# Moving the ranks of a list and the first part of its scatter to earlier stages of a graph network kernel

### Which function is being tuned?

```python
edge_index = jnp.stack([src, dst])
h = relu(layernorm(x)); x = x + L0(h)   # s, r = adj; segment_sum(xt[s], r)
h = relu(layernorm(x)); x = x + L1(h)   # attention: softmax over dst, then 25 spike steps per node
h = relu(layernorm(x)); x = x + L2(h)   # typed edges, both directions:
#   aggA = segment_sum(xs * m, dst);  aggB = segment_sum(xd * m, src)
h = relu(layernorm(x)); x = x + L3(h)   # two weighted convolutions
return x
```

### What was edited?

- Counting, starts and ranks run beside walk l0 instead of g1. One bucket is handled every second chunk: 26 iterations of four chunks count, 25 rank (50 buckets; the last two are empty). The scratch arrays move from H to EX, the two products of the starts from banks 6 and 7 to banks 2 and 3.
- The small DMAs of the list's chunk table are issued ahead of the table of L1, and the table is built at the end of `places`, inside walk l0, instead of after walk gb.
- GpSimd scatters the first 96 tiles between walk l0 and walk g1, and the other 736 after walk g1.
- The scatter is written out, 832 instructions with constant addresses that read PLACE and REC themselves. The loop, the two copies per batch and their buffers are gone.

```diff
     assert NB % SLOTS == 1
     BUCKETS = NIT
     assert NB <= BUCKETS - 2
-    COUNTS, RANKS = BUCKETS // RING, BUCKETS // 2
-    assert COUNTS * RING == BUCKETS and RANKS * 2 == BUCKETS and COUNTS + RANKS < NIT
     BATCH = 16
...
         R16 = H[0:RP, 4 * RK * P:5 * RK * P].bitcast(I16)
-        SAME, BEFORE, PLACEF, BUCKET = (H[:, 2880 + k * NT:2880 + (k + 1) * NT] for k in range(4))
-        RANGEF_SRC = H[0:1, 4 * RK * P:4 * RK * P + 4 * NCH]
+        SAME, BEFORE, PLACEF, BUCKET = (EX[:, k * NT:(k + 1) * NT] for k in range(4))
+        RANGEF_SRC = H[0:1, 0:4 * NCH]
...
+            sp.wait_ge(s_pair_src, 1)
+            with nc.allow_non_contiguous_dma(reason="two words per chunk"):
+                sp.dma_start(range_dram[1].rearrange("(j p) t -> p j t", p=RP),
+                             SMALL[0:RP, 52:56].rearrange("p (j t) -> p j t", t=2)).then_inc(s_range_src, 16)
+                sp.wait_ge(s_range_src, 16)
+                for k in range(2):
+                    sp.dma_start(RANGEF_SRC[0:1, k * NCH:(k + 1) * NCH],
+                                 range_dram[1][:, k:k + 1].rearrange("c o -> o c")).then_inc(s_range_src, 16)
+
...
-            sp.wait_ge(placed, 1)
-            sp.wait_ge(s_pair_src, 1)
-            with nc.allow_non_contiguous_dma(reason="two words per chunk"):
-                sp.dma_start(range_dram[1].rearrange("(j p) t -> p j t", p=RP),
-                             SMALL[0:RP, 52:56].rearrange("p (j t) -> p j t", t=2)).then_inc(s_range_src, 16)
-                sp.wait_ge(s_range_src, 16)
-                for k in range(2):
-                    sp.dma_start(RANGEF_SRC[0:1, k * NCH:(k + 1) * NCH],
-                                 range_dram[1][:, k:k + 1].rearrange("c o -> o c")).then_inc(s_range_src, 16)
-
 
...
             walk("l0", row_tabs[0], D)
+            def scatter(tiles):
+
+                for t in tiles:
+                    turn, k = divmod(t // BATCH, 2)
+                    if t % BATCH == 0 and turn:
+                        pool.wait_ge(listed[k], turn * (16 * BATCH))
+                    pool.indirect_dma_start(out=list_dram,
+                                            out_offset=bass.IndirectOffsetOnAxis(ap=PLACE[:, t:t + 1], axis=0),
+                                            in_=REC[:, 2 * t:2 * t + 2], in_offset=None).then_inc(listed[k], 16)
+
+            pool.wait_ge(placed, 1)
+            scatter(range(EARLY))
             pool.wait_ge(s_stored, 16 * (NG + 1))
             walk("g1", gat_tab, XW)
-
-            def list_batch(i, k):
-
-                if not isinstance(i, int):
-                    hold(pool, listed[k], i * (16 * BATCH))
-                now, rec = k * BATCH, k * 2 * BATCH
-                pool.tensor_copy(PLACE_NOW[:, now:now + BATCH],
-                                 PLACE[:, bass.ds((2 * i + k) * BATCH, BATCH)]).then_inc(batch_copied, 1)
-                pool.tensor_copy(REC_NOW[:, rec:rec + 2 * BATCH],
-                                 REC[:, bass.ds((2 * i + k) * (2 * BATCH), 2 * BATCH)]).then_inc(batch_copied, 1)
-                hold(pool, batch_copied, 4 * i + (2 * k + 2))
-                for t in range(BATCH):
-                    pool.indirect_dma_start(out=list_dram,
-                                            out_offset=bass.IndirectOffsetOnAxis(
-                                                ap=PLACE_NOW[:, now + t:now + t + 1], axis=0),
-                                            in_=REC_NOW[:, rec + 2 * t:rec + 2 * t + 2],
-                                            in_offset=None).then_inc(listed[k], 16)
-
-            pool.wait_ge(placed, 1)
-            for k in range(2):
-                list_batch(0, k)
-            with pool.Fori(1, NT // (2 * BATCH)) as i:
-                for k in range(2):
-                    list_batch(i, k)
+            scatter(range(EARLY, NT))
 
             for k in range(SLOTS):
                 pool.wait_ge(typed_stored[k], 16 * (NG * len(range(k, GB, SLOTS)) + 1))
...
                 pe.wait_ge(totals_ready, 1)
-                mm(bank(6)[:, 0:BUCKETS], LOWER[:, :], TOTALS, start=True, stop=True)
-                mm(bank(7)[:, 0:BUCKETS], ONE[:, :].to_broadcast([P, P]), TOTALS,
+                mm(bank(2)[:, 0:BUCKETS], LOWER[:, :], TOTALS, start=True, stop=True)
+                mm(bank(3)[:, 0:BUCKETS], ONE[:, :].to_broadcast([P, P]), TOTALS,
                    start=True, stop=True).then_inc(offsets_ready, 1)
 
             aggregate("l0", lambda i, u: hold(pe, weight_kept, RING * i + (u + 1)),
-                      lambda u, t: G3[:, u * CT + t, 0:D + 1])
+                      lambda u, t: G3[:, u * CT + t, 0:D + 1], parts=((NIT // 2, None, bucket_starts), (NIT // 2, None, None)))
             dense_groups("l1", W1X[:, :])
 
             AW = NP3 * HEADS
...
-            with pe.Fori(0, COUNTS) as i:
+            with pe.Fori(0, NIT) as i:
                 for u in range(RING):
                     spread_chunk(RING * i + u, u)
-            bucket_starts()
-            with pe.Fori(0, NIT - COUNTS) as j:
-                for u in range(RING):
-                    spread_chunk(RING * (j + COUNTS) + u, u)
 
             pe.wait_ge(z_made, 1)
             for h in range(HEADS):
...
-            aggregate("l0", lambda b: ACC[:, bass.ds(b * XW, D + 1)], D + 1)
+            step(v.tensor_copy(SAME.bitcast(I32), SRCF[:, :]))
+            step(v.tensor_single_scalar(BEFORE.bitcast(I32), SAME.bitcast(I32), 7, ALU.logical_shift_right))
+            step(v.tensor_copy(BUCKET, BEFORE.bitcast(I32)))
+            step(v.memset(ONES, 1.0))
+
+            def bucket(j, u):
+                return 2 * j + u // 2
+
+            def same_bucket(k):
+                return v.tensor_scalar(SAME, BUCKET, KCOL[:, bass.ds(k, 1)], None, ALU.is_equal)
+
+            def count(j, u):
+
+                if u % 2 == 0:
+                    k = bucket(j, u)
+                    hold(dve, counted, 2 * k + 1)
+                    same_bucket(k).then_inc(counted, 1)
+                    hold(dve, counted, 2 * k + 2)
...
+            def bucket_starts():
...
+                step(v.tensor_copy(ALLS, bank(3)[:, 0:BUCKETS]))
...
+            def rank(j, u):
...
+            def places():
+
+                dve.wait_ge(ranked, 4 * (BUCKETS - 2) + 1)
+                step(v.tensor_copy(SAME.bitcast(I32), PLACEF))
+                step(v.tensor_single_scalar(BEFORE.bitcast(I32), SAME.bitcast(I32), 7, ALU.logical_shift_right))
+                step(v.tensor_copy(BUCKET, BEFORE.bitcast(I32)))
+                stt(PLACEF, BUCKET, -float(P), PLACEF, ALU.mult, ALU.add)
+                stt(PLACEF, PLACEF, float(NT), BUCKET, ALU.mult, ALU.add)
+                step(v.tensor_copy(PLACE[:, :], PLACEF))
+                dve.sem_inc(placed, 1)
+                dve.wait_ge(s_range_src, 48)
+                chunk_table(RANGEF_SRC, RANGES_SRC)
+
+            dve.sem_inc(counted, 1)
+            aggregate("l0", lambda b: ACC[:, bass.ds(b * XW, D + 1)], D + 1,
+                      parts=((NIT // 2, count, bucket_starts), (NIT // 2 - 1, rank, places)))
...
-                        a_dst(c, u)
-                        hold(dve, wk.gathered[u], 16 * CT * (i + 1))
-                        v.tensor_copy(z_chunk(c), G3[:, u * CT:(u + 1) * CT, D:XW]).then_inc(a_src_kept, 1)
-                        hold(dve, a_src_kept, c + 1)
-                        hold(dve, kept[u], 16 * (i + 1))
-                        dve.nop(nofuse=True).then_inc(wk.free, 1)
-                        if beside:
-                            beside(j, u)
-
-            dve.sem_inc(counted, 1)
-            beside_scores(COUNTS, 0, count)
-            bucket_starts()
-            beside_scores(RANKS, COUNTS, rank)
-            places()
-            beside_scores(NIT - COUNTS - RANKS, COUNTS + RANKS, None)
+            with dve.Fori(0, NIT) as i:
+                for u in range(RING):
+                    c = RING * i + u
+                    a_dst(c, u)
+                    hold(dve, wk.gathered[u], 16 * CT * (i + 1))
+                    v.tensor_copy(z_chunk(c), G3[:, u * CT:(u + 1) * CT, D:XW]).then_inc(a_src_kept, 1)
+                    hold(dve, a_src_kept, c + 1)
+                    hold(dve, kept[u], 16 * (i + 1))
+                    dve.nop(nofuse=True).then_inc(wk.free, 1)
             dve.wait_ge(scored, NCH + 2)
             more, before, first = blocks(NCH - 1)
             hold(dve, more_scored, 2 * (before + more) + 2)
...
 
-            dve.wait_ge(s_range_src, 48)
-            chunk_table(RANGEF_SRC, RANGES_SRC)
```

More of the change, by code:

```diff
@@ L95, in program @@
     assert NB <= BUCKETS - 2
-    COUNTS, RANKS = BUCKETS // RING, BUCKETS // 2
-    assert COUNTS * RING == BUCKETS and RANKS * 2 == BUCKETS and COUNTS + RANKS < NIT
     BATCH = 16
+    EARLY = 6 * BATCH
     assert NT % (2 * BATCH) == 0
@@ L146, in program @@
         PLACE = sb("PLACE", [P, NT], I32)
-        PLACE_NOW = sb("PLACE_NOW", [P, 2 * BATCH], I32)
-        REC_NOW = sb("REC_NOW", [P, 2 * 2 * BATCH])
```

(60 more changed lines are left out.)

### What does the profiler show before the change?

One profiled execution on the slowest core, in us unless ns is written; L12 is line 12 of the kernel. 1 busy time (PEld: TensorE's weight loads), 2 busy tenths in 40 slices (PEclk: granted clock), 3 DMA queues, 4 the chain that ended last, 5 costly groups with the idle time before them and its releaser, 6 DMA issues.

```text
span 8356.4 us, 104362 instructions
## 1 busy us (share of the span) xinstructions
PE 3546.7 (42%) x14814; PEld 2895.5 (35%) x14815; DVE 3231.1 (39%) x6965; ACT 1354.5 (16%) x3103; POOL 5935.1 (71%) x5941
## 2 busy tenths in 40 slices
PE   1344443000002665334555554445444555454553
PEld 1244442000002555002444444444444444344442
DVE  4322225454414556993222222222243333433335
ACT  1000002433331111772000000000010000200001
POOL 0577773777777777877777777777757777477774
PEclk7555555555555666556555555555555555555555
DMA  1111111544453332002222221111121221122211
GB/s 39 52 51 51 51 51 43 133 120 116 116 131 82 84 84 71 1 1 86 64 64 63 63 58 51 51 51 51 49 55 52 52 52 52 48 52 52 52 52 47
DMA packets 335244, 521.32 MB, mean 62 GB/s; under 512 B 121172, under 2 KB 187560, under 8 KB 335200
## 3 DMA queue, kind: packets, MB, share of 16 engines
q0 software_dynamic: 186368, 330.08, 16.6%
q1 hardware_dynamic: 148831, 190.78, 7.6%
HBM read 421.31 MB, written 99.13 MB: 62 GB/s over the span
## 4 chain that ended last, share of the span: by engine, by line
POOL 29%; issue 26%; PE 19%; DVE 11%; DMA 8%; DVEq 5%; ACT 1%; SPq 1%; POOLq 0%; ACTq 0%
PE PS L728 18%; POOL GATHERED L604 17%; POOL list_dram L629 12%; DVE OH L1328 3%; DMA GATHERED<-gat_tab,IDX 2%; DVEq L309 2%; DVE OH L1322 2%; DMA GATHERED<-row_tab,IDX 1%; DMA gat_rows<-GATHERED 1%; DVE SM L1143 1%; DVE T L1133 1%; DMA GATHERED<-typed_tab,IDX 1%; DVEq L314 1%; DMA ROWI<-dst_rows 1%; DVE T L1344 1%
## 5 line engine op out<-in xcount | busy, mean ns | idle before, releaser
L728 PE MATMUL PS<-GATHERED,OH 128*128 128x128 f32 (+1 forms) x10240 | 2597.5, 435 | 2753.5 <-issue 986.7
L728 PEld LDWEIGHTS PS<-GATHERED,OH 128*128 128x128 f32 x10240 | 2253.7, 324 | 3156.5 <-issue 1351.3
L604 POOL DMA_INDIRECT GATHERED<-row_tab,IDX x2496 | 2387.7, 957 | 1156.7 <-issue 1120.4
L629 POOL DMA_INDIRECT list_dram<-REC_NOW,PLACE_NOW x832 | 1003.0, 1205 | 288.3 <-issue 249.9
L604 POOL DMA_INDIRECT GATHERED<-gat_tab,IDX x832 | 871.4, 1047 | 376.1 <-issue 215.3
L604 POOL DMA_INDIRECT GATHERED<-typed_b_tab,IDX x832 | 822.0, 988 | 261.3 <-issue 231.9
L604 POOL DMA_INDIRECT GATHERED<-typed_tab,IDX x832 | 812.5, 977 | 253.5 <-issue 240.4
L1328 DVE TENSOR_SCALAR OH<-IOTA,DSTF,WF 128x128 f32 x2048 | 584.0, 360 | 378.7 <-issue 353.7
L1344 DVE TENSOR_TENSOR X<-X,PS 128x128 f32 x512 | 147.1, 287 | 1298.4 <-PE PS L728 1297.8
L728 PE MATMUL PS<-T,OH 128*128 128x132 f32 x2048 | 434.2, 386 | 254.0 <-DVE OH L1322 92.4
L1344 DVE TENSOR_TENSOR T<-T,PS 128x128 f32 x512 | 146.5, 286 | 1013.3 <-PE PS L728 1012.2
(11 more groups left out here) (265 smaller groups left out, 3178.9 us busy)
## 6 DMA issues: line engine op xcount, KB each, us to landing
gat_rows<-GATHERED SPq DMA_DIRECT2D x208, 264.0 KB, 2.1
GATHERED<-gat_rows SPq DMA_DIRECT2D x208, 264.0 KB
GATHERED<-row_tab,IDX POOLq DMA_INDIRECT x2496, 2.5
ROWI<-dst_rows SPq DMA_DIRECT2D x208, 128.0 KB
GATHERED<-gat_tab,IDX POOLq DMA_INDIRECT x832
list_dram<-REC_NOW,PLACE_NOW POOLq DMA_INDIRECT x832
GATHERED<-typed_tab,IDX POOLq DMA_INDIRECT x832, 2.5
GATHERED<-typed_b_tab,IDX POOLq DMA_INDIRECT x832, 2.5
```

The lines of the kernel that those rows point to most:

```text
L604: pool.indirect_dma_start(out=rows, out_offset=None, in_=table, in_offset=bass.IndirectOffsetOnAxis(ap=IDX[:, k:k + 1], axis=0),).then_inc ...
L629: pool.indirect_dma_start(out=list_dram, out_offset=bass.IndirectOffsetOnAxis(ap=PLACE_NOW[:, now + t:now + t + 1], axis=0), in_=REC_NOW[: ...
L728: last = mm(bank(p)[:, 0:r.shape[1]], onehot(p, t), r, start=(t == 0), stop=(t == CT - 1))
```

### What were the times without the change?

| what | us |
|---|---|
| median of 3 runs | 8350.83 (8348.89 to 8359.62) |
| profiled execution, its time | 8358.13 |
| profiled execution, its span | 8356.4 |
| PE busy | 3546.7 (42%) |
| DVE busy | 3231.1 (39%) |
| ACT busy | 1354.5 (16%) |
| POOL (GpSimd) busy | 5935.1 (71%) |

### What was predicted before the run?

It took POOL to bound walks l0 and g1, and summed +80 - 83 + 33 + 5 - 3 - 30 + 12 to about +15 us over 8351, forecasting 8368 us, range 8325 to 8405.

### Did it help?

About level: a run takes 0.38% more time than it did.

The changed kernel takes 8386.38 us (median, 8376.98 to 8396.55) against 8355.17 us of the kernel before in the same comparison: ratio 1.0038, 95% interval 1.0027 to 1.0049. The profiled execution took 8390.03 us and has a span of 8388.5 us, 32.1 us more than before.

A forecast was written before the change was run, and what follows sets the result against it.

The forecast's parts named there:

- the ranks cost walk l0 about what they save in g1: Walks l0 and g1: moving the ranks takes some 83 us out of g1 and puts 75 to 80 us into l0.
- The 5 us allowed at the end of walk l0: End of walk l0: its last chunks may lose 5 us to the places.
- the early scatters overrun the gap by about 33 us: Gap between l0 and g1: 96 scatters take 150 to 155 us against POOL's 120.56 us wait; g1 starts about 33 us late.
- only 30 us of the shorter scatter count: Before walk l2: the scatter saves near 190 us and leaves the path, but only the removed 30 us wait counts.
- 12 come back: Start of walk l2: about 12 of the 30 us are given back, as first gathers meet two long VectorE additions.
- the delay of the chain up to the typed table: Chain to the typed table: moves by about +33 us, less 3 us for the chunk table.
- The 3 us for the chunk table: Chain to the typed table: the chunk table takes 3 us off its delay.

### Why was the prediction right, and where it was short?

The kernel became 31 us slower (8386.4 us against 8355.2), mainly for two reasons. First, the spike steps, which the change does not touch, became 25.8 us longer (436.7 us against 410.9): the change moved VectorE's code, and since then at least five instruction packets of 8192 bytes are moved in each pass of their loop, where none were in the 300 us looked at before. Second, the 96 early scatters delayed walk g1 by 30.0 us. In the profiled executions, against these 55.8 us stand 29.7 us of a wait that is gone and 13.6 us that the two walks l0 and g1 gained together; 19.4 us came back in walk l2 and behind it. The prediction had the early scatters and not the spike steps: it forecast 8368 us.

**The cause of the long spike steps is the place of the code.** In the changed kernel VectorE pauses for 4.33 to 4.62 us at each of the six borders between groups of nodes, and 26 instruction packets of 8192 bytes are moved in 300 us of these steps; before, VectorE was idle there for 0.14 us, and no packet was moved. Waits that are already met move the code and compute nothing. With 154 of them at the start of VectorE's program the loop stood at its former place, and the pauses vanished (410.6 us); with 256 they stayed (436.9 us). In the kernel before, 102 of them brought fetches and pauses of 2.2 us (426.3 us). With 154 of them put behind walk l0 the changed kernel took 8368.3 us, 18 us less. The loop has 358 instructions. It is fetched or not by its place alone: from number 1294 on, in five kernels, no packet was moved at its borders, and from 1140 and 1396 on three were at each. What makes one start differ from another was not shown.

**That the ranks cost walk l0 about what they save in g1** was right. The forecast was +80 and -83 us, and +75.2 and -88.8 were measured. Beside the ranks POOL issued 314 gathers in 460 us where 358 had been, in the walk that it bounds. The 5 us allowed at the end of walk l0, for turning the ranks into places, did not appear: the first scatter followed the last gather after 0.30 us.

**That the early scatters overrun the gap by about 33 us** was right; it was 30.0 us. Ninety-six scatters took 150 us where POOL had waited for 120.6. Four of them lasted 6.42 to 7.41 us instead of 0.96, each beside a 6.69 us operation of VectorE on two operands. With the early scatter left out the kernel took 8355.9 us instead of 8382.7, both with 154 met waits at the start. Beside a reduction of one operand, for 6.68 us at 1447.96 us, the scatters took 0.96 to 0.97 us.

**That only 30 us of the shorter scatter count, and that 12 come back,** was right. The wait before walk l2 fell from 30.8 to 1.1 us and walk l2 grew by 12.7 us. Of these 11 stand in its first two gathers, which meet VectorE's two long additions and take 6.50 and 6.40 us where 0.94 is usual. With the written-out scatter alone in the kernel before, the time was 8338.6 us against 8353.4, 15 us less. The size of the wait was chance in part: in the profiled execution of the kernel before, a single scatter took 35.93 us, 35 more than its neighbours.

**The step that failed** was the delay of the chain up to the typed table, the table that walk l2 gathers from: +33 us, less 3. It moved by 42.4 us (3871.25 to 3913.70 us). The gap and the two walks alone would have moved it by about 17 us. The other 25.8 us are those of the spike steps, which the sum put at nothing because the change does not touch them. So the forecast was near by luck. The ranks, the places and the gap came out some 18 us cheaper than it said (-13.6 us instead of -3, 0 instead of 5, 30 instead of 33), which hid most of the missing term, and it stayed 18 us short. Its own terms add up to 14 us, where the 8368 us stand for 17. That the changed kernel with its loop at the former place took the same 8368 us does not bear out the sum either: in that execution the stage of walk gb was 13 us longer than in the kernel before. The 3 us for the chunk table cannot be seen: the stage that it left became 2.0 us longer. The walks behind l2 were also taken as given; they took 6.7 us more, 4.9 of them in walk l2b, and the cause of that was not looked for.

What is not settled is why the place of the code also moves walk l0 by 15 us (1155.0 and 1155.2 us in two kernels with 154 waits at the start, 1139.2 to 1140.9 in three without them or with 256). Code fetches are not it: from 850 to 1380 us, beside the ranks, no instruction packet is moved in the changed kernel, nor with the 154 waits (the DMA view has q0 alone, with 11504 and 11169 packets). What differs is that a gather takes longer in the mean there, 1209 ns instead of 1164 from 860 to 1320 us.

The spread of walk gb, on the other hand, goes with TensorE's granted clock. From 2680 to 3300 us it was 0.65 to 0.67 in three of the eight profiled executions, and the stage took 763.6 to 765.6 us; at 0.63 and 0.64 it took 770.3 and 770.4 us, and at 0.62, in three, 775.8 to 778.1 us. Kernels with the same VectorE code from walk g1 on stand at both ends. What sets the clock was not looked for.

### What carries over to other kernels?

Work that is moved from one stage to another may cost there nearly what it had cost: POOL bounds both walks here, and the ranks made l0 75.2 us longer and g1 88.8 us shorter. Whether work fits into a gap in which an engine waits has to be counted with the durations that it has beside what runs in the gap: 96 scatters at 1.26 us fill 121 us, and here they took 150. Take each part of such a change alone; here the written-out scatter gained 15 us, the early scatter cost 27, and the two hid each other. When an untouched loop, here of 358 instructions, gets slower and the profile says "issue" at its back edge (the jump from its end to its start), look at the instruction queue in the DMA view and at how many instructions the change added or removed ahead of the loop. And when an experiment undoes one cost, compare every stage and not only the one that it aims at: here the moved code gave back 26 us in one stage and took 14 in another.

### What did the runs show of the hardware?

A loop of 358 instructions on VectorE cost 0 to 26 us more over six back edges by its place in the program alone (410.6 to 436.9 us for the spike steps), and the end-to-end time of an otherwise equal kernel moved by 18 us with it. At each border VectorE went on 2.13 to 2.25 us after its last operation, when one packet of 8192 bytes had started, or after 4.3 to 4.8 us, when two had; the packets of a border start about 2.4 to 2.8 us apart.

Single scatters took up to 35.93 us, while the longest instruction of VectorE in that execution lasted 6.71 us. The timeline of POOL in the kernel before, while VectorE ran its spike steps with no pause:

```profile
3420.72 35.93 POOL L629 DMA_INDIRECT list_dram<-REC_NOW,PLACE_NOW  x1 [2.06 <-issue]
3456.95 0.95 POOL L629 DMA_INDIRECT list_dram<-REC_NOW,PLACE_NOW  x1 [0.30 <-issue]
```

In six of the seven other profiled executions such scatters lasted from 8.3 to 34.0 us, at varying times of the spike steps. In the kernel before with 102 met waits added there was none, and the scatter ended at 3867 us instead of 3902. The 30 us by which POOL came too late for walk l2 in the kernel before are thus, in the profiled execution, no more than this one scatter. VectorE ran operations of about 0.6 us on two operands without a pause meanwhile; whether they held it was not tried.
